# Rows at the seam of an image's halves fetched by DMA, with one matmul per part in place of the corner matmuls

### What is the reference?

```python
# layer 0
pooled = jnp.mean(x, axis=(2, 3))
hdn = jax.nn.gelu(pooled @ w1 + b1, approximate=False)
weights = jax.nn.sigmoid(hdn @ w2 + b2).reshape(b * c, 1, K, K)      # K = 7
out = conv_general_dilated(pad_reflect(x), weights, feature_group_count=b * c)
# layer 1
gx, gy = _depthwise3x3(x, _SOBEL_X), _depthwise3x3(x, _SOBEL_Y)
edge = (gx ** 2 + gy ** 2).mean(axis=1, keepdims=True)
edge = (edge - edge.min((2, 3))) / (edge.max((2, 3)) + 1e-06)
sigma = 0.6 + 0.6 * edge
g = jnp.exp(-offs ** 2 / (2.0 * sigma[..., None] ** 2)); g = g / g.sum(axis=-1, keepdims=True)
out = (_shift_stack(pad_w(x), W, axis=3) * g).sum(axis=-1)           # along a row
out = (_shift_stack(pad_h(out), H, axis=2) * g).sum(axis=-1)         # along a column
```

### What does the change do?

The rows that the two halves need of each other are copied by DMA to spare partitions (64 to 69 and 96 to 107) of the tile `halo`. For Sobel there are two DMAs a channel (`load_y_seam`), for the vertical blur two more (`load_b_seam`). `banded` keeps only its 128x512 matmul, and `seam` adds the fetched rows with matmuls of 6 or 12 contracted rows: two each for `ps_gx` and `ps_gy`, one for each `ps_blur`. A channel then has 16 banded and 7 seam matmuls, where it had 16 banded and 32 corner matmuls. The convolution's halo matmul contracts 42 rows where it had 128.

```diff
+EDGE_X, EDGE_Y, EDGE_V = 7, 8, 7
+N_BLOCKS = 10
+SEAM = 6
...
-        y_parts = sb("y_parts", [P, 2, HALVES, W + 2], F32R)
+        y_parts = sb("y_parts", [P, HALVES, 2, W + 2], F32R)
...
-        band = sb("band", [P, N_BANDS, 3, P], F32R)
+        band = sb("band", [P, N_BLOCKS, P], F32R)
...
+        halo_rows = slice(0, 2 * PAD * K)
+        y_rows = slice(64, 64 + 2 * PAD)
+        b_rows = slice(96, 96 + 2 * SEAM)
...
+            def load_y_seam(m):
+                alone(sp.wait_ge(y_low, m + 1), "sp")
+                need(sp, sobel_mm, 2 * m)
+                pitch = 4 * (W + 2)
+                for side in range(2):
+                    row, part = ((0, 1), (P - 1, 0))[side]
+                    run = 2 * (W + 2) - 2
+                    src = bass.AP(tensor=y_parts, offset=row * pitch + part * 2 * (W + 2),
+                                  ap=[[pitch, 1], [1, 3], [1, run]])
+                    at = y_rows.start + side * PAD
+                    dst = halo[at:at + PAD, side].rearrange("p a b w -> p (a b w)")[:, 0:run]
+                    sp.dma_start(dst.bitcast(F32), src.bitcast(F32)).then_inc(y_seam_in, 16)
+
+            def load_b_seam(b):
+                alone(sp.wait_ge(b_low, b + 1), "sp")
+                need(sp, vblur_mm, 3 * b)
+                pitch = 4 * W
+                for side in range(2):
+                    row, part = ((0, 1), (P - PAD, 0))[side]
+                    src = bass.AP(tensor=b_parts, offset=row * pitch + part * W,
+                                  ap=[[pitch, PAD], [2 * W, 2], [1, W]])
+                    at = b_rows.start + side * SEAM
+                    dst = halo[at:at + SEAM, side].rearrange("p a b w -> p (a b w)")[:, 0:W]
+                    sp.dma_start(dst.bitcast(F32), src.bitcast(F32)).then_inc(b_seam_in, 16)
...
+                    m, b = 2 * n, 2 * n - C
+                    if back:
+                        load_b_seam(b)
                     if front:
                         load_hankel(2 * n + 1, i * 2 + 1)
                         if ahead:
@@ -298,10 +322,16 @@
                             load_x(n + 1, k, i + 1, 1)
                     if back and behind:
                         store(n - 1 - PAIRS, k - 1, i - 1, 1)
+                    if front and behind:
+                        load_y_seam(m - 2)
                     if stream:
                         load_stream(2 * n + C, k + 1, i * 2)
+                    if back:
+                        load_b_seam(b + 1)
                     if front and ahead:
                         load_hankel(2 * n + 2, i * 2 + 2)
+                    if front and behind:
+                        load_y_seam(m - 1)
                     if stream:
                         load_stream(2 * n + C + 1, k + 1, i * 2 + 1)
...
-            def banded(ps, kind, parts, start, stop):
-
-                last = None
+            def banded(ps, kind, parts, start):
+
                 for j, part in enumerate(parts):
-                    nc.tensor.matmul(ps[:, :, :], band[:, kind, 0], part, start=start and j == 0, stop=False)
-                    nc.tensor.matmul(ps[:, 0], band[:, kind, 1], part[:, 1], start=False, stop=False)
-                    last = nc.tensor.matmul(ps[:, 1], band[:, kind, 2], part[:, 0], start=False,
-                                            stop=stop and j == len(parts) - 1)
+                    nc.tensor.matmul(ps[:, :, :], band[:, kind], part, start=start and j == 0, stop=False)
+
+            def seam(ps, at, kind, rows):
+
+                for j, part in enumerate(rows):
+                    last = nc.tensor.matmul(ps[:, :, :], band[at, kind], part, start=False,
+                                            stop=j == len(rows) - 1)
                 return last
...
-                    last = nc.tensor.matmul(ps_conv[:, :, :], taps[:, tp, K], halo[:, :, u, xp, 0:W],
+                    last = nc.tensor.matmul(ps_conv[:, :, :], taps[halo_rows, tp, K], halo[halo_rows, :, u, xp, 0:W],
...
-                    banded(ps_blur[d], BLUR + d, (b_parts[:, 0], b_parts[:, 1]), True, True).then_inc(vblur_mm, 1)
+                    banded(ps_blur[d], BLUR + d, (b_parts[:, 0], b_parts[:, 1]), True)
+
+            def vertical_seam(b):
+                pe.wait_ge(b_seam_in, 32 * (b + 1))
+                for d in range(PAD):
+                    seam(ps_blur[d], b_rows, EDGE_V + d, (b_seam,)).then_inc(vblur_mm, 1)
+
+            halo_flat = halo.ap().rearrange("p t a b w -> p t (a b w)")
+            y_seam = [halo_flat[y_rows, :, hl * (W + 2):hl * (W + 2) + W] for hl in range(2)]
+            b_seam = halo_flat[b_rows, :, 0:W]
+            part = lambda s, hl: y_parts[:, :, hl, 1 + s:1 + s + W]
 
             def sobel_x(m):
                 pe.wait_ge(y_low, m + 1)
-                part = lambda s, hl: y_parts[:, hl, :, 1 + s:1 + s + W]
                 need(pe, edge_add, 2 * m)
-                banded(ps_gx, SMOOTH, (part(1, 0), part(1, 1)), True, False)
-                banded(ps_gx, SMOOTH_NEG, (part(-1, 0), part(-1, 1)), False, True).then_inc(sobel_mm, 1)
+                banded(ps_gx, SMOOTH, (part(1, 0), part(1, 1)), True)
+                banded(ps_gx, SMOOTH_NEG, (part(-1, 0), part(-1, 1)), False)
 
             def sobel_y(m):
-                part = lambda s, hl: y_parts[:, hl, :, 1 + s:1 + s + W]
-                banded(ps_gy, DIFF, (part(1, 0), part(1, 1), part(-1, 0), part(-1, 1)), True, False)
-                banded(ps_gy, DIFF2, (part(0, 0), part(0, 1)), False, True).then_inc(sobel_mm, 1)
+                banded(ps_gy, DIFF, (part(1, 0), part(1, 1), part(-1, 0), part(-1, 1)), True)
+                banded(ps_gy, DIFF2, (part(0, 0), part(0, 1)), False)
+
+            def sobel_seam(m):
+                pe.wait_ge(y_seam_in, 32 * (m + 1))
+                seam(ps_gx, y_rows, EDGE_X, y_seam).then_inc(sobel_mm, 1)
+                seam(ps_gy, y_rows, EDGE_Y, y_seam).then_inc(sobel_mm, 1)
...
                         vertical(b)
+                        vertical_seam(b)
                     if front and behind:
                         sobel_x(m - 2)
                         sobel_y(m - 2)
+                        sobel_seam(m - 2)
                     if front:
                         convolve(n, 1)
                     if back:
                         vertical(b + 1)
+                        vertical_seam(b + 1)
                     if front:
                         if behind:
                             sobel_x(m - 1)
                         group_mean(n)
                         if behind:
                             sobel_y(m - 1)
+                            sobel_seam(m - 1)
...
+    for j in range(PAD):
+        above, below = 64 + j, 64 + PAD + j
+        out[above, EDGE_X, P - 1] = out[below, EDGE_X, 0] = (-1.0, 0.0, 1.0)[j]
+        out[above, EDGE_Y, P - 1] = (1.0, 2.0, 1.0)[j]
+        out[below, EDGE_Y, 0] = -(1.0, 2.0, 1.0)[j]
+        for hl in range(2):
+            above, below = 96 + 2 * j + hl, 96 + SEAM + 2 * j + hl
+            for d in range(1, PAD + 1):
+                if j < d:
+                    out[above, EDGE_V + d - 1, P + j - d] = 1.0
+                if j + d >= PAD:
+                    out[below, EDGE_V + d - 1, j + d - PAD] = 1.0
```

More of the change, by code:

```diff
@@ L114, in build @@
         halo_in = [sem(f"halo_in{j}") for j in range(6)]
+        y_seam_in = sem("y_seam_in")
+        b_seam_in = sem("b_seam_in")
         mlp_in = sem("mlp_in")
@@ L214, in _ @@
         def _(sp):
-            sp.dma_start(images[:, 0:N_BANDS * 3 * P], bands).then_inc(const_in, 16)
+            sp.dma_start(images[:, 0:N_BLOCKS * P], bands).then_inc(const_in, 16)
             sp.wait_ge(cleared, 4)
@@ L280, in write_table, with enter @@
                     sp.wait_ge(s, 48 * (k + 1))
-            def enter(k, last_store):
+            def enter(k, last_store, first_seam=lambda: None, last_seam=lambda: None):
                 for u in range(2):
@@ L286, in enter @@
                 load_mlp(k)
+                first_seam()
                 last_store()
+                last_seam()
                 write_table(k)
@@ L315, in last_store, with first_seam, last_seam @@
                         store((k - 1) * PAIRS + (PAIRS - 1), k - 1, PAIRS - 1, 1)
+                def first_seam():
+                    if front:
+                        load_y_seam((k + 1) * C - 2)
+                def last_seam():
+                    if front:
+                        load_y_seam((k + 1) * C - 1)
                 if stream:
-                    enter(k + 1, last_store)
+                    enter(k + 1, last_store, first_seam, last_seam)
                 else:
+                    first_seam()
                     last_store()
+                    last_seam()
             with sp.Fori(0, C) as c:
@@ L384, in split_y @@
                 pool.wait_ge(y_high, m + 1)
-                pool.tensor_tensor(y_parts[:, 1, :, 1:1 + W], slot(i, u), y_parts[:, 0, :, 1:1 + W].bitcast(F32),
```

(21 more changed lines are left out.)

### What does the profiler show before the change?

One profiled execution on the slowest core, in us unless ns is written; L12 is line 12 of the kernel. 1 busy time (PEld: TensorE's weight loads), 2 busy tenths in 40 slices (PEclk: granted clock), 3 DMA queues, 4 the chain that ended last, 5 costly groups with the idle time before them and its releaser, 6 DMA issues. The chain is left out here.

```text
span 18341.1 us, 303027 instructions
## 1 busy us (share of the span) xinstructions
PE 15080.8 (82%) x75328; PEld 12776.8 (70%) x75328; DVE 15886.1 (87%) x20118; ACT 6372.5 (35%) x11905; POOL 11246.0 (61%) x11814
## 2 busy tenths in 40 slices
PE   3878888888888888888888888888888888888864
PEld 2667767676776767767676776767777676776754
DVE  1239989898998989989898998989899898998989
ACT  1333333333333333333333333333333333333321
POOL 1336666666666656666666666666666666666654
PEclk9889989898998989989898998989989898998976
DMA  3333333333333333333333333333333333333310
GB/s 78 78 77 88 89 81 90 83 88 84 88 90 81 89 83 89 89 84 88 82 88 84 89 89 82 90 82 88 86 85 90 81 88 84 89 88 71 72 42 26
DMA packets 1969725, 1510.10 MB, mean 82 GB/s; under 512 B 132384, under 2 KB 1924384, under 8 KB 1969504
## 3 DMA queue, kind: packets, MB, share of 16 engines
q1 hardware_dynamic: 1969632, 1509.25, 36.3%
HBM read 1060.38 MB, written 291.13 MB: 74 GB/s over the span
## 5 line engine op out<-in xcount | busy, mean ns | idle before, releaser
L598 PE MATMUL ps_conv<-x_parts,taps 128*128 128x512 f32 x21504 | 5326.5, 403 | 438.6 <-POOL taps L352 438.6
L598 PEld LDWEIGHTS ps_conv<-x_parts,taps 128*128 128x128 f32 x21504 | 4057.6, 192 | 1390.0 <-POOL taps L352 452.6
L334 POOL TENSOR_TENSOR pair_sum<-images 128x512 f32 (+1 forms) x3072 | 3406.4, 1137 | 650.5 <-POOL y_std L381 360.3
L352 POOL TENSOR_TENSOR taps<-hankel,taps 128x1024 fp32r<-128x1024 f32 x1024 | 2772.4, 2707 | 1207.4 <-ACT taps L482 1019.4
L584 PE MATMUL ps_blur<-b_parts,band 128*128 128x512 f32 x6144 | 2906.6, 473 | 508.4 <-DVE b_parts L728 341.0
L714 DVE TENSOR_TENSOR blurred<-blurred,pair_sum 128x512 f32<-128x512 f32 x3072 | 3200.5, 1042 | 70.7
L339 POOL TENSOR_TENSOR result<-result,blurred 128x512 f32<-128x512 f32 x1024 | 1520.7, 1485 | 2163.2 <-ACT result L453 2163.2
L603 PE MATMUL ps_conv<-halo,taps 128*128 128x512 f32 x3072 | 1225.9, 519 | 1838.4 <-DMA halo<-x_parts 1838.4
L754 DVE SCALAR_TENSOR_TENSOR x_parts<-x_raw,x_mean,x_parts 128x524 fp32r<-128x524 f32 x1024 | 1863.3, 1821 | 978.7 <-ACT x_parts L487 978.7
L709 DVE TENSOR_TENSOR pair_sum<-pair_sum,gauss 128x512 f32<-128x512 f32 x3072 | 2668.2, 894 | 4.2 <-DVE edge L778 2.2
L584 PE MATMUL ps_gy<-y_parts,band 128*128 128x512 f32 x6144 | 2518.2, 410 | 0.0
(11 more groups left out here) (112 smaller groups left out, 25579.6 us busy)
## 6 DMA issues: line engine op xcount, KB each, us to landing
hankel<-tap_table SPq DMA_DIRECT2D x1024, 448.0 KB, 3.9
x_stream<-in_x SPq DMA_DIRECT2D x1024, 256.0 KB, 3.2
x_raw<-in_x SPq DMA_DIRECT2D x1024, 256.0 KB, 3.6
out<-result SPq DMA_DIRECT2D x1024, 256.0 KB, 2.2
halo<-x_parts SPq DMA_DIRECT2D x6144, 28.5 KB
tap_beyond<-tap_table SPq DMA_DIRECT2D x96, 224.0 KB, 3.9
hankel<-tap_beyond SPq DMA_DIRECT2D x1024, 21.0 KB
hankel<-in_w SPq DMA_DIRECT2D x16, 416.0 KB, 3.6
```

The costliest lines, as they stand in the source:

```text
L334: pool.tensor_tensor(pair_sum[:, d - 1], slot(i, u, -d), slot(i, u, d), ALU.add).then_inc(sums, 1)
L352: pool.tensor_tensor(taps[:, 1], rev, taps[:, 0].bitcast(F32), ALU.subtract).then_inc(taps_low, 1)
L598: nc.tensor.matmul(ps_conv[:, :, :], taps[:, tp, d], x_parts[:, :, u, xp, d:d + W], start=(j == 0 and d == 0), stop=False)
```

### What were the times without the change?

| what | before |
|---|---|
| median time of three runs | 18349.05 us |
| span of the profiled execution | 18341.1 us |
| nearest timed run | 18337.23 us |
| TensorE (PE) busy | 15080.8 us, 82% |
| its weight loads (PEld) | 12776.8 us, 70% |
| VectorE (DVE) busy | 15886.1 us, 87% |
| ScalarE (ACT) busy | 6372.5 us, 35% |
| GpSimd (POOL) busy | 11246.0 us, 61% |
| mean DMA traffic | 82 GB/s |

### Faster or slower?

The edit cost 12.1% of the run time.

The changed kernel took 20565.83 us (median of four runs, 20542.17 to 20569.0) against 18345.81 us of the kernel before in the same comparison: a ratio of 1.1208, 95% interval 1.1192 to 1.1224. It is 2,220 us slower. The prediction was 18,830 us in a range of 18,000 to 19,400 us.

A forecast was written before the change was run, and what follows sets the result against it. VectorE, busy 474.97 of 500 us, was taken as close to the bound. A net stall of about 1.0 us in each of 480 streaming bodies, on top of 18,341 us, gave 18,830 us, range 18,000 to 19,400 us.

The forecast's parts named there:

- the loss comes from SyncE's order: In SyncE's program: second stream load issued behind the second Sobel seam, which waits for y_parts' split; 0.4 to 1.4 ms lost.
- a shorter TensorE could give VectorE only its short wait for the convolution's input: At VectorE's wait behind TensorE's chain: shorter TensorE work directly gives back 0.81 us a body, no more.
- its other side: Sobel runs far enough ahead for the stream load, the 0.81 us wait goes: about 17,950 us; chance of faster 0.26.
- the size of the wait for the stream load: On VectorE: a stall of 1.6 to 3.7 us a body for x_stream, 0.8 to 2.9 us net of 0.81 us.
- The term that missed most: End of y_parts' split, ahead of the seam issues: 9032.19, perhaps pulled forward to 9030.1 by 2.1 us saved on TensorE.
- The saving itself: On TensorE: a channel loses 3.8 us of corner matmuls, gains 1.7 us of seam matmuls; 2.1 us less.
- The second term: On SyncE after y_parts' split: two seam issues and the load's own take about 1.0 us, the landing 3.2 us.
- the lower part of its own sum: VectorE's added stall in 480 streaming bodies: about 1.0 us a body chosen from 0.8 to 2.9, giving 18,830 us.
- other steps slip with it: Reason given for about 1.0 us a body: other steps of the body move later too; no separate size given.
- the upper end: Top of the summed stall on VectorE: 2.9 us in each of 480 streaming bodies, 1.4 ms.

### Why was the prediction wrong?

The main cause of the outcome is the place of one stream load in SyncE's program. With the second stream load of a body issued ahead of the second Sobel seam, and nothing else altered, the changed kernel took 18435.08 us in place of 20565.83 us, so without that order 2,131 of the 2,220 us are not lost. The order closes a loop: the halo copies land, TensorE ends Sobel, y_parts is split, SyncE issues the seam copies and only then the stream load, VectorE takes its statistics and splits x, and the next halo copies start. The larger part of the loss is then paid on TensorE, which works at half clock for about 8 us of each body. In the changed kernel with 16 idle-filling matmuls a body, bodies with the clock up took 33.4 us and bodies with it low 37.55 us, against 32.4 us in the kernel before and 37.6 us in the changed one. The kernel before with only the seam copies took 20524.74 us, though it kept all its corner matmuls.

- That the loss comes from SyncE's order was right. The prediction said that the stream load would be issued behind the split of y_parts and that VectorE would wait for it. VectorE's wait for it is 3,041 us of the changed kernel's span. The Trainium skill, page "DMA: Bandwidth & Descriptors", section "Anatomy of one DMA — SWDGE (gpsimd) path", says that DMA engines do not wait on semaphores and that any wait happens on the issuing sequencer before dispatch. It says so of DMAs issued by GpSimd, and for those of SyncE the runs agree: the kernel before with a single semaphore wait added on SyncE, and no DMA more, lost 704 us, and VectorE waited 4.2 us a body for a load whose own landing was no slower.
- That a shorter TensorE could give VectorE only its short wait for the convolution's input came out close. The prediction read 0.81 us in one body; between 8000 and 10000 us the mean is 70.8 / 58 = 1.2 us. With the matmuls changed and no seam copied the kernel took 17916.22 us against 18362.17 us, which is 446 us or 0.87 us in each of 512 bodies. The prediction had 17,950 us for its other side.
- The step that failed is the size of the wait for the stream load: 1.6 to 3.7 us a body forecast, 6.0 us measured. The forecast added the end of the split of y_parts, 28.46 us behind the start of the halo copies or up to 2.1 us less, and 4.2 us from there to the landing, and took off the 28.99 us at which VectorE wants the load. The three were 29.50, 4.95 and 28.30 us in the body read, which is 6.15 us.
- The term that missed most was the split of y_parts, and with it TensorE's stretch from the halo's landing to the end of Sobel. The prediction let it shrink by up to 2.1 us; it grew from 9.63 to 11.10 us. It had priced the matmuls at full clock, and the granted clock was 0.50 for about 8 us of that stretch, behind 8.7 us idle where it was 3.9 us before. With the clock at 1.00 the same stretch took 7.1 us. So the clock costs about 4 us a body here, and the prediction had no term for it. In time it is at least 928 us, as with 32 filling matmuls the changed kernel took 19638.17 us. The saving itself was also smaller than 2.1 us a channel: at 1.00 the ten blocks of Sobel before took 4.76 us, so 16 blocks 7.6 us, and the 23 matmuls of the change took 6.2 us, 1.4 us less, an estimate from these rows.
- The second term was the link from the split to the load. The prediction gave two seam issues and the load's own 1.0 us together. Two seam issues take 1.42 us, the load's issue starts 1.95 us behind the split's end and takes 0.40 us. From the split to the statistics it was 4.95 us, 0.75 us more than the 4.2 us forecast.
- The choice of the lower part of its own sum (1.0 us a body out of 0.8 to 2.9) was wrong too. It rested on "other steps slip with it"; no row was read for it. Even the upper end, 1.4 ms, would have been too low.

The shares don't add up to 2,220 us and needn't, as they act on one loop. The wait alone costs 704 us and the copies, where the load isn't behind them, 519 us; together in the one loop, with the clock falling, they cost the 2.2 ms. Neither the order nor the clock makes more than a small part of the loss by itself. With the order and the clock up a body took 33.4 us, 1.0 us more than before; with the issues exchanged and the clock low for most of an 11.5 us stretch it took 33.50 us. The saving of the matmuls, 446 us where it stands alone, is worth nothing beside them: with the seam copies the kernel takes 20,525 us with the corner matmuls and 20,566 us with the seam matmuls.

What stays open: how the 519 us that the copies still cost after the exchange divide between the seams of the blur, ahead of the loads of taps and images, and those of Sobel. VectorE's wait for the stream load, 0.9 us a body, and that for b_parts, 0.6 us, remain in that run; the two kinds of copy were not run apart. How long the low clock lasts behind an idle stretch was not explained either, and so not why the run with 16 filling matmuls keeps to one kind of body for a time and then to the other.

### What carries over to other kernels?

Before a small DMA is put into a queue's program, list the loads that stand behind it and ask what its wait makes them wait for. A fetch that depends on a late result belongs behind every load that depends on nothing, and the test is cheap: add the bare wait to the old kernel. Look at whether the new dependence closes a loop through the engine that sets the pace. And where a loop grows longer, price TensorE's next stretch at the clock that it has behind its longer idle time, not at the clock of before. Read more than one body of such a kernel: here one program had bodies of 33.4 us and of 37.55 us, and its mean time showed neither.

### What did the runs show of the hardware?

- TensorE's busy time did not fall with its work: 75,328 matmuls took 15,080.8 us and 49,728 took 15,079.0 us, at a mean granted clock of 0.897 and 0.801. Busy time has to be read with the clock beside it.
- With TensorE at work all the time, the clock was low for about 3 us behind 3.9 us idle, about 6 us behind 7.4 us and about 8 us behind 8.7 us. But in the run with 16 filling matmuls it was low for about 8 us behind 4.9 us idle, and with the two issues exchanged, in one body, for about 10 us behind 3.7 us idle. The length is no plain function of the idle time.
- Matmuls on a band of zeros kept the granted clock at 1.00 while they ran. Behind them it stayed at 1.00 in one body with 1.3 us idle and fell to 0.50 in another with 1.2 us idle.
- The same program can run at two paces that each last: 20 bodies of 33.4 us at a mean granted clock of 0.94, and 17 bodies of 37.55 us at 0.86.
- Two seam copies of 6.0 KB take SyncE 1.42 us, 0.7 us each, where the issue of the 256 KB stream load takes 0.4 us.
